# A graph network in one kernel: products of the entry on GpSimd, a first half-sweep that begins bank by bank, and two epilogues that transpose

**Profiler page.** One profiled execution on the slowest core, in us unless ns is written; L12 is line 12 of the kernel. 1 busy time (PEld: TensorE's weight loads), 2 busy tenths in 40 slices (PEclk: granted clock), 3 DMA queues, 4 the chain that ended last, 5 costly groups with the idle time before them and its releaser, 6 DMA issues.

```text
span 1716.7 us, 19445 instructions
## 1 busy us (share of the span) xinstructions
PE 1627.1 (95%) x6698; PEld 1204.5 (70%) x6698; DVE 1350.0 (79%) x1154; ACT 1133.7 (66%) x1341; POOL 157.6 (9%) x206
## 2 busy tenths in 40 slices
PE   3499899999999999999999999999998999999998
PEld 3277686777878787777788787877775767754454
DVE  6687888878888988888888889888699999971122
ACT  7777977777767878777776676767564555552232
POOL 0000000000000000000000000000001110027775
PEclk9699999999999999999999999999999999999999
DMA  5298896989889898999888897979201212239997
GB/s 189 99 379 332 318 382 230 337 322 346 339 318 367 299 386 297 370 326 368 329 323 338 315 374 260 381 279 348 75 0 49 80 54 76 80 105 341 346 320 241
DMA packets 76318, 460.02 MB, mean 268 GB/s; under 512 B 9361, under 2 KB 19025, under 8 KB 22097
## 3 DMA queue, kind: packets, MB, share of 16 engines
q1 hardware_dynamic: 72144, 450.62, 71.1%
q0 software_dynamic: 4096, 8.40, 1.4%
HBM read 454.75 MB, written 4.19 MB: 267 GB/s over the span
## 4 chain that ended last, share of the span: by engine, by line
PE 67%; DVE 12%; ACT 6%; POOL 5%; DMA 5%; issue 4%; ACTq 0%; POOLq 0%; DVEq 0%; SPq 0%
PE ps L1380 51%; POOL operand L1243 5%; DVE lo L924 4%; PE ps L1317 3%; PE ps L1295 3%; PE ps L1297 3%; PE ps L1257 3%; PE ps L1296 2%; PE ps L1299 2%; DMA operand<-rows,sm 2%; DVE sm L1143 2%; DVE sm L1141 2%; DMA raw<-adj_t 2%; DMA raw<-adj 1%; ACT hi L686 1%
## 5 line engine op out<-in xcount | busy, mean ns | idle before, releaser
L924 DVE TENSOR_TENSOR lo<-raw,hi 128x2048 fp32r<-128x2048 f32 x345 | 789.5, 2291 | 147.7 <-PE ps L1380 105.5
L1380 PE MATMUL ps<-hi,split_x 128*128 128x512 f32 x2896 | 722.0, 391 | 0.0
L1380 PEld LDWEIGHTS ps<-hi,split_x 128*128 128x128 f32 x2896 | 546.2, 189 | 119.1
L686 ACT CAST hi<-raw 128x2048 fp32r<-128x2048 f32 x230 | 438.0, 1913 | 155.6 <-DMA raw<-adj_t 138.2
L1380 PE MATMUL ps<-lo,split_x 128*128 128x512 f32 x1448 | 407.2, 403 | 19.8 <-DVE lo L924 16.9
L1380 PEld LDWEIGHTS ps<-lo,split_x 128*128 128x128 f32 x1448 | 259.1, 188 | 110.5 <-issue 49.0
L683 ACT ACTIVATE hi<-raw 128x2048 fp32r<-128x2048 f32 x123 | 235.6, 1917 | 73.9 <-DMA raw<-adj 41.0
L1317 PE MATMUL ps<-raw,operand 128*128 128x512 f32 x472 | 208.2, 597 | 6.5 <-issue 6.5
L1317 PEld LDWEIGHTS ps<-raw,operand 128*128 128x128 f32 x472 | 89.6, 192 | 111.5 <-issue 110.4
L1214 POOL TENSOR_TENSOR pairs<-near_w 128x8 f32<-128x8 f32 (+2 forms) x9 | 1.8, 200 | 1428.4 <-ACT near_w L768 1428.4
L1243 POOL DMA_INDIRECT operand<-rows,sm x128 | 121.9, 952 | 41.1 <-issue 36.3
(11 more groups left out here) (213 smaller groups left out, 1306.1 us busy)
## 6 DMA issues: line engine op xcount, KB each, us to landing
raw<-adj_t SPq DMA_DIRECT2D x354, 1024.0 KB, 5.1
raw<-adj SPq DMA_DIRECT2D x64, 1024.0 KB, 5.3
kept<-adj_t SPq DMA_DIRECT2D x5, 1024.0 KB, 9.5
operand<-rows,sm POOLq DMA_INDIRECT x128, 4.4
out<-res SPq DMA_DIRECT2D x8, 256.0 KB, 4.5
rows<-operand SPq DMA_DIRECT2D x7, 256.0 KB, 5.6
rows<-operand SPq DMA_DIRECT2D x1, 192.0 KB, 2.0
ball_bias<-b_ball SPq DMA_DIRECT2D x1, 64.0 KB, 3.0
```

The source lines that it names most:

```text
L686: nc.scalar.copy(hi[:, n % HI, :], tile).then_inc(hi_ready, 1)
L924: nc.vector.tensor_tensor(lo[:, n % LO, :], loaded(s, t), hi[:, n_hi % HI, :].bitcast(F32), ALU.subtract).then_inc(lo_ready, 1)
L1380: ins = nc.tensor.matmul(ps[:, 4 * half + b, :], w, tile[:, b * BANK:(b + 1) * BANK], start=(t == 0 and j == 0), stop=True, skip_group_che ...
```

**Timings so far.**

| | before |
|---|---|
| time, median of three | 1718.38 us |
| profiled execution | 1718.54 us, span 1716.7 us |
| TensorE (PE) busy | 1627.1 us, 95% |
| VectorE (DVE) busy | 1350.0 us, 79% |
| ScalarE (ACT) busy | 1133.7 us, 66% |
| GpSimd (POOL) busy | 157.6 us, 9% |
| DMA | 460.02 MB, mean 268 GB/s |
| chain that ended last | PE 67%, DVE 12%, ACT 6%, POOL 5%, DMA 5%, issue 4% |

**Task.**

```python
h = relu(layernorm(x)); x = x + L0(h)   # hyperbolic layer
h = relu(layernorm(x)); x = x + L1(h)   # swish(adj @ h @ W + b), twice
h = relu(layernorm(x)); x = x + L2(h)   # A_n @ h @ W_in + A_n.T @ h @ W_out
h = relu(layernorm(x)); x = x + L3(h)   # 4 nearest neighbours added to adj

def L0(h):
    res = proj(mobius_matvec(weight, h))             # tanh(|mx|/|h| * artanh(|h|)) * mx / |mx|, mx = h @ weight.T
    hyp_bias = proj(expmap0(bias))
    h = proj(mobius_add(res, hyp_bias))              # needs |res|^2, |bias|^2 and <res, bias> of each row
    xt = logmap0(h)
    h = proj(expmap0(adj @ xt))
    xt = relu(logmap0(h))
    return proj(expmap0(xt))
```

**Change tried.** Four things change.

- The product `h*h` of both halves moves to GpSimd; VectorE sums it. ScalarE's round for the second half goes away.
- Once, TensorE turns the weight and the bias point and multiplies them into one row, bias times weight, in every partition. GpSimd multiplies `h` by that row, and VectorE sums it: this gives `<mx, bias>` without `mx`. The last of the four sums stands in the chain of small operations, behind "q".
- The operand signals every four tiles, and the first tile of the first half-sweep waits for the signal of one bank at a time.
- The two epilogues of the hyperbolic layer turn `yT` by `transpose` instead of multiplying by the identity.

```diff
@@ -63,7 +63,7 @@
 
 
 KINDS = ["enter", "none"] + [s[3] for s in SWEEPS]
-WEIGHT = {"ball": "ident", "swish": "swish", "swish_norm": "swish", "columns": "out",
+WEIGHT = {"swish": "swish", "swish_norm": "swish", "columns": "out",
           "rows": "in", "embed": "embed", "fold": "last", "last": "last"}
 
 YT, NAT, NEARS = ([f"{n}{q}" for q in range(4)] for n in ("yT", "nat", "near"))
@@ -74,18 +74,20 @@
 
 STEPS = {
     "enter": {
-        "v": [n + "0" for n in NORM_V] + [n + "1" for n in NORM_V]
-        + ["hT_00", "hT_10", "hT_20", "hT_30", "hh0", "hh_sum0", "hT_01", "hT_11", "hT_21", "hT_31"]
-        + ["mb0", "mb_sum0", "mb1", "mb_sum1", "floor", "h_clip"]
+        "v": [n + "0" for n in NORM_V[:7]] + ["bw_parts"] + [n + "0" for n in NORM_V[7:]] + [n + "1" for n in NORM_V[:7]]
+        + ["bw"] + [n + "1" for n in NORM_V[7:]]
+        + ["hT_00", "hT_10", "hT_20", "hT_30", "hh_sum0", "hT_01", "hT_11", "hT_21", "hT_31", "hb_sum0", "hh_sum1",
+           "floor", "h_clip"]
         + ["h_" + n for n in ARTANH_V]
-        + ["hn_inv", "arg", "arg2", "cap", "mx_inv", "q", "q_sq", "x2", "xy", "xy1", "top", "left", "x2y2",
+        + ["hn_inv", "arg", "arg2", "cap", "mx_inv", "q", "hb_sum1", "q_sq", "x2", "xy", "xy1", "top", "left", "x2y2",
            "den", "den_floor", "den_inv", "top_q", "a", "c", "ax2", "cxy", "m_half", "m_part", "cc", "m_sum",
            "m_guard", "m_floor", "m_clip"]
-        + ["m_" + n for n in ARTANH_V] + ["m_inv2", "m_scale", "a_out", "c_out", "out0", "out1"],
+        + ["m_" + n for n in ARTANH_V] + ["m_inv2", "m_scale", "a_out", "c_out"]
+        + [f"out_{q}{h}" for h in range(2) for q in range(4)],
         "a": ["std0", "h_00", "h_10", "h_20", "h_30", "std1", "h_01", "h_11", "h_21", "h_31",
-              "mx_sq0", "hh1", "mx_sq1", "norms", "h_ln", "tanh", "m_norm", "m_ln"]
+              "mx_sq0", "mx_sq1", "norms", "h_ln", "tanh", "m_norm", "m_ln"]
         + [f"cb_{q}{h}" for h in range(2) for q in range(4)],
-        "p": [f"{n}_{q}{h}" for h in range(2) for n in ("hT", "mx") for q in range(4)]},
+        "p": ["bw_parts", "bw"] + [f"{n}_{q}{h}" for h in range(2) for n in ("hT", "mx") for q in range(4)]},
     "none": {"v": [], "a": [], "p": []},
     "ball": {
         "v": ["s_sum", "relu_sum", "s_floor", "s_inv", "s_scale", "u_norm", "u_floor", "u_inv", "u_scale",
@@ -276,6 +278,8 @@
         two_rows = sb("two_rows", [P, P], F32R)
         sq_part = sb("sq_part", [HK, 2, 2, P], F32R)
         near_w = sb("near_w", [P, NK, TOPK])
+        bias_row = near_w[:, :, :].rearrange("p k t -> p (k t)")
+        ball_w, ball_b = (sm[:, 20 + 4 * i:24 + 4 * i, :].rearrange("p a b -> p (a b)") for i in range(2))
         pairs = sb("pairs", [P, 2, GROUP, 2])
         gs = sb("gs", [P, 2, 3, GROUP])
         dlast = sb("dlast", [P, NK])
@@ -341,6 +345,7 @@
         tile_done = sem("tile_done")
         sx_hi, sx_lo = sem("sx_hi"), sem("sx_lo")
         step = {"v": sem("v_step"), "a": sem("a_step"), "p": sem("p_step")}
+        squared = sem("squared")
         setup_v, setup_a, setup_g = sem("setup_v"), sem("setup_a"), sem("setup_g")
         zt_done, zt_hi, zt_lo = sem("zt_done"), sem("zt_hi"), sem("zt_lo")
         sq_flat, sq_hi, sq_lo = sem("sq_flat"), sem("sq_hi"), sem("sq_lo")
@@ -400,7 +405,7 @@
 
             half = g // (NG // 2)
             if s < 2:
-                wait(eng, "v", 0, f"out{half}")
+                wait(eng, "v", 0, f"out_{g % (NG // 2)}{half}")
                 return
             e = OPERAND_OF[s - s % 2] + half + 2
             who, name = OPERAND[KINDS[e]]
@@ -716,13 +721,10 @@
                             did(0, f"h_{k % HK // QUARTER}{h}", ins)
                 steps.own()
                 for h in range(2):
-                    if h == 1:
-                        for _ in square_sums(0, "hh1", by_tile(sink(2)), half_of(rows, 1), half_of(w(9), 1)):
-                            pass
                     for _ in square_sums(0, f"mx_sq{h}", by_tile(sink(h)), nat(h), half_of(w(10), h), repeat(0),
                                          lambda q: wait(act, "p", 0, f"mx_{q}{h}")):
                         pass
-                wait(act, "v", 0, "hh_sum0")
+                wait(act, "v", 0, "hh_sum1")
                 did(0, "norms", nc.scalar.activation(sm[:, 11:13, :], sm[:, 9:11, :], ACT.Sqrt))
                 wait(act, "v", 0, "h_clip")
                 logs(w(14), "h_")
@@ -894,6 +896,13 @@
                 did(e, "var" + part, nc.vector.scalar_tensor_tensor(v(4), v(3), P / 4.0, v(2), ALU.mult, ALU.add))
                 did(e, "vareps" + part, nc.vector.tensor_scalar(v(5), v(4), 1.0 / P, LN_EPS, ALU.mult, ALU.add))
                 yield next(when, None)
+                if part == "0":
+                    wait(dve, "p", 0, "bw_parts")
+                    nc.vector.tensor_copy(ball_w, ps[:, 0, 0:P])
+                    did(e, "bw_parts", nc.vector.tensor_copy(ball_b, ps[:, 1, 0:P]))
+                if part == "1":
+                    wait(dve, "p", 0, "bw")
+                    did(e, "bw", nc.vector.tensor_copy(bias_row, ps[:, 4, 0:P]))
                 wait(dve, "a", e, "std" + part)
                 did(e, "rstd" + part, nc.vector.reciprocal(v(7), v(6)))
                 did(e, "shift" + part, nc.vector.scalar_tensor_tensor(v(8), v(1), -0.5, v(7), ALU.mult, ALU.mult))
@@ -945,18 +954,21 @@
                     dve.wait_ge(x_in[h], 16)
                     for _ in norm_stats(0, range(h * HK, (h + 1) * HK), lambda i: half_of(w(i), h), iter(()), str(h)):
                         pass
-                pad = [flat(half_of(operand[0], h)) for h in range(2)]
+                pad = [half_of(operand[0], h) for h in range(2)]
+
+                def summed(name, dst, n):
+
+                    dve.wait_ge(squared, n + 1)
+                    did(0, name, row_sum(dst, pad[n % 2]))
+
                 for h in range(2):
                     for q, cols in enumerate(BANKS):
                         wait(dve, "p", 0, f"hT_{q}{h}")
                         did(0, f"hT_{q}{h}", nc.vector.tensor_copy(work[:, h, cols], acc(h)[:, cols]))
                     if h == 0:
-                        did(0, "hh0", nc.vector.tensor_tensor(by_tile(pad[0]), half_of(rows, 0), half_of(rows, 0), ALU.mult))
-                        did(0, "hh_sum0", row_sum(half_of(w(9), 0), by_tile(pad[0])))
-                for h in range(2):
-                    wait(dve, "a", 0, f"mx_sq{h}")
-                    did(0, f"mb{h}", nc.vector.tensor_tensor(by_tile(pad[h]), nat(h), per_feature(ball_bias), ALU.mult))
-                    did(0, f"mb_sum{h}", row_sum(half_of(w(13), h), by_tile(pad[h])))
+                        summed("hh_sum0", half_of(w(9), 0), 0)
+                summed("hb_sum0", half_of(w(13), 0), 1)
+                summed("hh_sum1", half_of(w(9), 1), 2)
                 wait(dve, "a", 0, "norms")
                 did(0, "floor", nc.vector.tensor_scalar(sm[:, 11:13, :], sm[:, 11:13, :], MIN_NORM, None, ALU.max))
                 did(0, "h_clip", nc.vector.tensor_scalar(w(14), w(11), CLIP, None, ALU.min))
@@ -970,6 +982,7 @@
                 did(0, "cap", nc.vector.tensor_scalar(w(27), w(27), MAX_NORM, None, ALU.min))
                 did(0, "mx_inv", nc.vector.reciprocal(w(28), w(12)))
                 did(0, "q", nc.vector.tensor_tensor(w(28), w(27), w(28), ALU.mult))
+                summed("hb_sum1", half_of(w(13), 1), 3)
                 did(0, "q_sq", nc.vector.tensor_tensor(w(29), w(28), w(28), ALU.mult))
                 did(0, "x2", nc.vector.tensor_tensor(w(29), w(29), w(10), ALU.mult))
                 did(0, "xy", nc.vector.tensor_tensor(w(30), w(28), w(13), ALU.mult))
@@ -1007,7 +1020,8 @@
                         n_ = h * HK + k
                         ins = nc.vector.scalar_tensor_tensor(operand[0][:, n_, :], nat(h)[:, k, :], sm[:, 31, n_:n_ + 1],
                                                              by_tile(flat2(work))[:, n_, :], ALU.mult, ALU.add)
-                    did(0, f"out{h}", ins)
+                        if k % QUARTER == QUARTER - 1:
+                            did(0, f"out_{k // QUARTER}{h}", ins)
 
             def add_rows(half, src, scale, when, ready=None, done=None):
 
@@ -1207,6 +1221,20 @@
             nc.gpsimd.memset(two_rows[0:1, :].bitcast(F32), 1.0).then_inc(setup_g, 1)
             nc.gpsimd.memset(two_rows[32:33, :].bitcast(F32), 1.0).then_inc(setup_g, 1)
 
+            def enter_products():
+
+                pool.wait_ge(setup_g, 4)
+                pad = [half_of(operand[0], h) for h in range(2)]
+                for h in range(2):
+                    wait(pool, "a", 0, f"h_3{h}")
+                    if h == 1:
+                        wait(pool, "v", 0, "hh_sum0")
+                    nc.gpsimd.tensor_tensor(pad[0], half_of(rows, h), half_of(rows, h), ALU.mult).then_inc(squared, 1)
+                    wait(pool, "v", 0, "hb_sum0" if h == 1 else "bw")
```

(26 more changed lines are left out.)

**Predicted.** The serial entry, then a chain of waits almost all TensorE, was taken to bound the kernel. Entry 6.0, sweep start 4.0 and epilogues 2.5 made 12.5 us off 1718.4: 1706 us, range 1701 to 1711.

**After the run.** New time over old: 0.9955, so close to no change.

The changed kernel takes 1711.57 us, the median of six runs (1709.90 to 1715.31), against 1719.07 us for the kernel before in its six runs (1717.37 to 1722.47): 7.5 us less, a ratio of 0.9955 with a 95% interval of 0.9940 to 0.9969, or 5.3 to 10.3 us. The profiled execution took 1712.31 us, with a span of 1710.5 us against 1716.7. The forecast was 1706 us with a range of 1701 to 1711, so the direction came out and the size did not: 12.5 us were forecast.

The account below looks back on a forecast made before the run.

Parts of the forecast that it names:

- The entry is serial: Entry before TensorE's first half-sweep: TensorE cannot start until it ends, so every microsecond off its chain moves the end.
- a product on GpSimd: Entry: GpSimd makes four products of 128x2048 at 4.56 us each, starting when the first half is normalised, near 21.2.
- the identity products of the two epilogues: Epilogues: 32 identity products keep TensorE busy for 7.5 us, 0.23 each, where a transpose takes 0.12 us.
- 6.0 in the entry: Entry: "floor" starts 8.6 us earlier; the last bias sum costs 2.3 us, a table load 0.3, leaving 6.0 us.
- 4.0 at the start of the sweep: First tile of the sweep: begun bank by bank, only the last bank follows the last output, 4.0 us less.
- 2.5 in the epilogues: Epilogues: transposes for identity products save 3.6 us, of which 2.5 counted because parts of the sweeps wait for VectorE.
- The step that failed: Entry: GpSimd's products end near 25.8, 30.3, 34.9 and 39.5, the third with its sum in at 37.2, beside ScalarE's squares.
- a rival: Entry: GpSimd and VectorE slow each other, products near 9 us, fourth ends near 57, about 1720 us; slower given 0.02.
- the 37.7 forecast: Entry: "floor" starts at 37.7 instead of 46.3, after ScalarE's last squares at about 37.0, 8.6 us earlier.
- table load: Entry's scalar chain: a table load loses its cover, costing 0.3 us.
- the last bank: Start of the sweep: only this bank of four follows the last output, about 1.3 us, against 5.4 us for four.

**Why the prediction was wrong.**

**What was right.** The entry is serial and its end starts TensorE, so that time taken there counts; a product on GpSimd is short enough (3.60 and 4.5 us measured, 4.56 forecast for each); and the identity products of the two epilogues lie on TensorE's path. The kernel got faster by 7.5 us. Forecast were 12.5 us: 6.0 in the entry (the stretch before the first half-sweep), 4.0 at the start of the sweep, 2.5 in the epilogues.

**The step that failed: moving products to GpSimd costs VectorE nothing as long as GpSimd's own chain ends in time.** The forecast counted only when GpSimd's products end. That the two engines disturb each other appeared only as a rival, and for the wrong operations: GpSimd's products would become longer, near 9 us. They did not. VectorE was held instead, and at the one place where the whole entry stood behind it. The small step that finishes the second half's statistics (128x16, 0.18 us before) took 3.13 us and ended within 0.03 us of GpSimd's first product. All of the second half came 3.2 us later: the step behind the square roots ("floor"), which heads the chain of small operations, started at 40.97 us instead of the 37.7 forecast. It then lost another 1.7 us to GpSimd's fourth product. That makes 4.9 us. The 0.3 us forecast for a table load did not appear: from "floor" to the outputs 18.94 us passed against 14.95 before, which is this hold and the 2.3 us of the last sum. So of the 6.0 us forecast for the entry 1.3 were left: VectorE's first output came at 59.91 instead of 61.23. These 4.7 us lost in the entry are the main cause of the shortfall of 5 us.

Two runs show it from both sides. With GpSimd's first product made to wait for that small step alone, the step took 0.17 us, the outputs started at 55.78 and the first tile product at 57.05 instead of 61.18, and the kernel took 1709.03 us, 11.0 us less than the kernel before beside it (the whole change: 7.5 us less). With one unused GpSimd product added to the kernel before, the step took 3.29 us instead of 0.18 and the first tile product came at 69.39 instead of 66.00; the time, 1722.64 against 1720.00 us, has an interval of the ratio that just includes no change (0.9998 to 1.0030).

The page "SBUF — State Buffer" of the Trainium skill, section "Who interferes with whom", states that a VectorE instruction with two inputs in SBUF contends with a GpSimd instruction that reads SBUF, that the one that starts first keeps the shared ports for its whole length, and that instructions with at most one SBUF input outside VectorE's two-port modes go on freely. By that rule the trace agrees: the step with two SBUF inputs was held to the product's end, while sums of 128x2048 (2.29 us) and copies out of PSUM (0.7 us each) kept their lengths beside the same products. The same section counts `tensor_scalar` among those that can enter a two-port mode; here the fp32 one on 128x64 was held, 1.86 us instead of 0.20.

**The start of the sweep: right mechanism, 4.0 us forecast, 2.9 measured.** From the start of the rows that ScalarE makes for the outputs to the slot of the first tile being free, it took 71.35 - 59.84 = 11.5 us before and 67.17 - 58.52 = 8.65 us after. The term that was mis-sized is the last bank: the forecast let it take 1.3 us behind the last output and let the others hide behind the outputs ahead. It took 2.6 us: the last output ends at 64.53 and the slot is free at 67.17. TensorE cannot keep up with the outputs there. Its granted clock is 0.50 (1.2 GHz) when it starts, after 23.4 us without work, and its first tile took from 61.18 to 67.17, 6.0 us, without a gap. In the kernel before it started at the same half clock and took 5.35 us (66.00 to 71.35). The windows of TensorE in the changed kernel (window; length, busy us, granted clock, DMA share, GB/s):

```profile
42.00:61.00 19.00, 0.00 (x0) 0.50 0.00 0
61.00:65.00 4.00, 3.82 (x5) 0.50 0.00 0
65.00:66.00 1.00, 1.00 (x2) 0.60 0.05 16
66.00:68.00 2.00, 2.00 (x6) 1.00 0.00 0
```

In the kernel before:

```profile
66.00:69.00 3.00, 3.00 (x4) 0.50 0.00 0
69.00:70.00 1.00, 1.00 (x3) 0.84 0.00 0
```

In the changed kernel the longest product of this stretch took 1192 ns and the usual one 592. The change can start TensorE at most three quarters of the outputs earlier, 3.5 us here; 0.6 us of it went because the first tile took longer. That 0.6 us is not shown to come from the change. The first tile took 5.35, 5.48 and 6.13 us in three kernels that start it behind the whole half, and 5.56, 5.99 and 6.60 us in three that start it bank by bank, each time at the half clock first.

The page "TensorE: Matmul & The Clock Gate" of the Trainium skill, section "What's actually happening", says that the array's clock passes a gate set by how busy TensorE has lately been. By that rule the trace agrees, with 0.50 after the idle stretch and 1.00 from 66 us on.

**The epilogues: 2.5 us forecast, 3.1 measured.** Each of the two lost 1.8 us of TensorE's time (3.57 to 1.74). I had allowed 1.1 us of the sum for waits for VectorE; only about 0.6 was taken. With the transposes alone the kernel took 1715.26 us against 1720.00.

**The sum as measured.** 1.3 + 2.9 + 3.1 = 7.3 us by the rows of the first 365 us, 7.5 us by the times. That they meet so closely is partly chance: the interval of the times is 5.3 to 10.3 us, and the two profiled executions end 6.2 us apart. With the entry's products left as they were and the other two parts in place, the kernel took 9.2 us off (1710.79 against 1720.00), the whole change 7.5: the part with the most code and the largest term was worth nothing at the end that these runs can tell apart.

**What stays open.** Whether a first tile that ends 1 to 4 us earlier brings the end of the kernel forward by as much. In the changed kernel the lead over the kernel before was 8.6 us at the first product with `weight_in` (920.70 against 929.29) and 5.5 us at the first with `weight_embed` (1113.67 against 1119.13). With the first GpSimd product delayed it fell from 12.3 to 8.2 us there, and with the entry's products left as they were it stayed at 7.7 and 7.8. TensorE's waits for VectorE between 640 and 1035 us were 6.2 us before, 6.7 in the changed kernel, 10.1 with the first product delayed and 6.2 with the entry's products left alone. These are single executions, and no run isolates why. What the last sum costs by standing inside the chain of small steps (2.3 us by its row) was not tried either.

**What to carry to other kernels.**

Before work goes to GpSimd, list what VectorE does during it, not only when GpSimd is done: an operation of 0.2 us with two SBUF inputs that starts just after a long GpSimd product is held until the product ends (3.1 and 3.3 us here), and if it stands at the head of a chain, the chain moves. One wait can be enough, so that the product starts behind the small operation instead of ahead of it (here the sweep then started 4.1 us earlier, and the first tile was done 3.5 us earlier), and sums and PSUM reads are the work to put beside it. An earlier start of TensorE after a long idle stretch is to be priced at the granted clock of that stretch, not at the warm one.

**What the runs showed of the hardware that was not expected.**

- The time of a GpSimd product depends on its operands: `h*h` with one source given twice took 3.60 us, `h` times a broadcast row 4.5 us, both on 128x2048. Neither became longer beside VectorE's sums.
- A VectorE reciprocal of 128x16 that started at 21.53, 0.06 us after GpSimd's product, took 0.25 us as before; the operation with two SBUF inputs right behind it was held for 3 us.
- The granted clock does not tell everything. TensorE's 32 weight products of the first half begin slowly, though the rows give a clock of 1.00. In the kernel before, 0.28 us without work lay ahead of them, single ones took 421 ns up to about 25 us and 275 ns from there, and all took 4.92 us. In the changed kernel, after 3.4 us without work, single ones took 421 ns from 26 to about 31 us, and all took 6.58 us; with one GpSimd product added to the kernel before, again after 3.4 us, 5.66 us. The cause was not isolated. The changed kernel's rows:

```profile
25.90:28.00 2.10, 2.10 (x10) 1.00 0.99 417
28.00:31.00 3.00, 3.00 (x16) 1.00 0.22 90
```
